# A scan kernel with expert tiles: the first batch's last tiles handed to the second batch, a tile moved in the others, and x times D on TensorE

## The chip, the cores and the metric

The program runs on one core of one Trainium2 chip. The metric is the device time of one execution in microseconds (us), the median over runs.

## What is computed

The input x has 16 batches of 512 tokens with 512 features, float32. Each batch is normalised (xn). One branch is a selective scan with 16 states per feature, the other picks two of eight experts per token and takes the mean of their outputs. The result is x plus the product of the two branches.

```python
x_dbl = einsum('bld,kd->blk', xn, x_proj_w)              # 128 + 16 + 16 columns
delta = softplus(x_dbl[..., :128] @ dt_proj_w.T + dt_proj_b)
dA, dBx = exp(delta * A), delta * B * xn                 # 512 features x 16 states
state = dA_t * state + dBx_t                             # over 512 time steps
y = sum_n(state * C) + xn * D                            # D: one number per feature
all_out = relu(xn @ expert_w[e] + expert_b[e])           # 8 experts
g = silu(mean of the 2 experts with the highest gate)
out = x + y * g
```

## The kernel before

Features lie on the 128 partitions in four groups (dt), time on the free axis. A batch is 64 **units** j, j = 16 dt + n, one for each feature group and state. A unit is: the exp of delta times A on ScalarE into one of three PSUM banks (`da_unit`, L764), the scan on VectorE (L1061), the product of the state with C, and four TensorE transposes that add this product to y in PSUM. In 44 of the 64 units the product is VectorE's (`p_sb`, L1071, added by L1230). In the other 20 it is GpSimd's (`pp_sb`, L548, added by L1247). GpSimd also makes dBx for two units at a time (L537). Since there are three banks, the exp of a unit waits until the product of the unit three before it is done.

The expert branch sorts the rows of a batch by expert into 15 **tiles** of 128 rows, by GpSimd's indirect DMAs to memory (L559). They are issued at the end of the batch before. For a tile, `load_rows` (ScalarE's queue, L793) fetches rows, `turn_rows` (TensorE, L1199) turns them by four transposes, ScalarE copies them out (L779), TensorE multiplies them by the expert's weights (four products L1214 and the bias L1216, into the single bank `z_ps`), and ScalarE takes the relu (L785). The next tile waits until the relu has read `z_ps`. The rest of the chain of a batch are **steps** on another single bank, `proj_ps`, whose users follow one another in a fixed order: Z1 to Z3 and NZ0 (the product that gives delta), and for the next batch NT0 to NT3 (transposes of xn, L1156, copied to xT by L693), NX (the projections, L1164), NK (the counts for the sort, L1184 and L1185), NR and NS.

Everything is placed by tables of unit numbers, and each engine runs its own instructions in this order. `TILE_AT` gives the unit of each tile. Its turn stands 4 units earlier, its copy 1 later, its relu 6 later (7 after a tile at a unit of 16 to 32). Batch 0 has its own table, and so has the last batch. What is queued at a unit on ScalarE is written in the function `batch`. The steps' products on VectorE stand in `FRONT`: the sort's arithmetic (`rank`, L1007 to L1048) at unit 40, which needs NK.

x times D is made by ScalarE: `times_d` writes xD at units 62, 20, 32 and 47 for the four groups, and TensorE adds it by four transposes at n = 1 of each group (L1237).

SyncE issues, in order: the weights of tiles (L405, each waits until its buffer's tile is done), B and C of the next batch written out to memory (`send_bc`, L371, tied to tile 11 in the program, behind the weights of tile 13, which wait for tile 10), the loads that spread them over the partitions (L376), and the load of x of the batch after the next (`load_x`, L361), which also waits for the sort's writes. Batch b's normalisation of x (L623) stands on ScalarE two units into the batch before.

```python
TILE_AT = {j: i for i, j in enumerate((8, 11, 15, 18, 22, 26, 30, 34, 37, 40, 44, 47, 51, 54, 58))}
FIRST_TILE_AT = {17 + (i * 32) // 10: i for i in range(TILES)}
TURN_LEAD = 4
RELU_LAG = 6
XD_AT = {62: 0, 20: 1, 32: 2, 47: 3}
```

Of the kernel before, what the change touches and what calls it, by code (L numbers as in the profile page):

```python
# [25 lines left out]
FIRST_STEPS = {0: "Z1", 9: "Z2", 16: "NT0", 18: "NT1", 21: "NT2", 24: "NT3", 25: "NX0", 27: "NX1", 30: "Z3",  # L26
# [8 lines left out]
FIRST_COPY_AT = {6: "Z1", 15: "Z2", 22: "NT0", 24: "NT1", 27: "NT2", 29: "NT3", 31: "NX0", 34: "NX1", 37: "Z3",  # L35
# [11 lines left out]
XD_AT = {62: 0, 20: 1, 32: 2, 47: 3}  # L47
# [35 lines left out]
def build(nc, x, xw, dw, db, alog, dpar, gw, gb, ew, eb, out):  # L83
# [20 lines left out]
    with ctx:  # L104
        def sb(name, shape, dt=F32):
            return ctx.enter_context(nc.sbuf_tensor(name, shape, dt))
# [507 lines left out]
        def _(act):  # L614
# [224 lines left out]
            times_d(0, 0, 0)  # L839
            act.wait_ge(a_ready, 1)  # L840

            def batch(b, par, pair):
# [4 lines left out]
                for j in range(UNITS):  # L847
                    if j - LOAD_LAG in tiles and tiles[j - LOAD_LAG] + 2 < TILES:
                        load_rows(b, par, tiles[j - LOAD_LAG] + 2)
                    if j in ROWS_AT and nxt:  # L850
# [45 lines left out]
                    if j in XD_AT and XD_AT[j] > 0:  # L896
                        times_d(b, par, XD_AT[j])
                    elif j in XD_AT and nxt:
                        times_d(b + 1, 1 - par, 0)
# [28 lines left out]
        def _(dve):  # L928
# [218 lines left out]
        def _(pe):  # L1147
# [190 lines left out]
```

## Time and profile before

| | |
|---|---|
| runs | 2080.89, 2082.71, 2089.23 us, median 2082.71 |
| profiled execution | 2084.19 us, its span 2082.5 us |
| mean granted TensorE clock | 0.943 |
| busy: TensorE, VectorE, ScalarE, GpSimd | 87, 90, 73, 90% of the span |

The profile is of one execution. Its span is 1.7 us shorter than that execution's time. The first scan starts at 45.8 us, the last at 2061.5. Between the first scans of two batches lie 144.5 us for batch 0, 123.7 to 127.8 for batches 1 to 14, and batch 15 takes 114.7 to its last scan. A busy share is an average over all of this: which engine waits for which is to be read at a place.

### The profile page before, as it was taken

To read this page: it belongs to the slowest core of one execution; us is meant where nothing else is said; L and a number is where in the kernel's file an instruction comes from. 1 tells how busy PE (TensorE), PEld (TensorE's weight loads), DVE (VectorE), ACT (ScalarE), POOL (GpSimd) and SP (SyncE) were. 2 spreads that over 40 slices of the span, in tenths; PEclk is the share of its full clock that TensorE was granted. 3 is DMA by queue.
4 is the path that set the end of the run, shared out by engine and by line. 5 is a ranking of instruction groups with operands and counts; after the bars stand their busy time and mean duration, and the time that the engine had idled before them with its cause. 6 is when DMAs were issued, how large, how long until landed. Compare 5 with 4: busy or idle time off the path is not lost.

```text
span 2082.5 us, 30329 instructions
## 1 busy us (share of the span) xinstructions
PE 1812.1 (87%) x8688; PEld 1189.3 (57%) x8688; DVE 1867.7 (90%) x2596; ACT 1517.1 (73%) x3010; POOL 1866.3 (90%) x1004
## 2 busy tenths in 40 slices
PE   4698998989889798998989989798997989889895
PEld 2465655656556465655656556465655656556563
DVE  4777999898999989999898999989989898999997
ACT  4656768687686867768687696867878677686664
POOL 2958999999899999998999999999998999999996
PEclk8798998999999999998999999999999999999997
DMA  8669899898898979889898997979989898998995
GB/s 312 237 200 367 284 312 356 268 383 260 326 331 275 376 243 384 280 298 351 268 377 261 335 342 257 373 246 384 300 283 362 253 364 277 315 347 272 396 308 143
DMA packets 279350, 640.76 MB, mean 308 GB/s; under 512 B 22272, under 2 KB 22784, under 8 KB 268944
## 3 DMA queue, kind: packets, MB, share of 16 engines
q1 hardware_dynamic: 185776, 446.36, 60.9%
q10 hardware_dynamic: 68832, 125.34, 16.2%
q0 software_dynamic: 24576, 67.13, 11.3%
q8 instruction: 70, 1.15, 0.2%
q14 instruction: 96, 0.79, 0.1%
HBM read 516.58 MB, written 122.16 MB: 307 GB/s over the span
## 4 chain that ended last, share of the span: by engine, by line
PE 34%; ACT 18%; DVE 13%; DMA 13%; issue 13%; POOL 6%; SPq 2%; ACTq 1%; DVEq 0%; POOLq 0%
PE z_ps L1214 17%; DMA xn<-in_x 8%; ACT scan_ps L764 5%; DVE scan_ps L1061 5%; PE y_ps L1230 4%; PE proj_ps L1164 4%; POOL dbx L537 3%; DMA bc_rows<-bc_row 3%; DVE p_sb L1071 3%; DVE h_sb L1061 3%; PE y_ps L1247 2%; PE xt_ps L1199 2%; PE proj_ps L1156 1%; ACT xn L623 1%; ACT tok L635 1%
## 5 line engine op out<-in xcount | busy, mean ns | idle before, releaser
L537 POOL TENSOR_TENSOR dbx<-b_sb,u_sb 128x1024 f32<-128x1024 f32 x512 | 1241.9, 2554 | 73.7 <-DVE u_sb L973 37.8
L1214 PE MATMUL z_ps<-w_sb,xsT 128*128 128x512 f32 x1920 | 913.8, 621 | 47.8 <-ACT r_sb L785 25.0
L1061 DVE TENSOR_TENSOR_SCAN scan_ps<-scan_ps,dbx 128x512 f32<-128x512 f32 x704 | 852.9, 1219 | 90.9 <-ACT scan_ps L764 84.8
L764 ACT ACTIVATE scan_ps<-delta,a_sb 128x512 f32<-128x512 f32 x1024 | 699.0, 687 | 213.0 <-DVE p_sb L1071 196.2
L1214 PEld LDWEIGHTS z_ps<-w_sb,xsT 128*128 128x128 f32 x1920 | 363.8, 200 | 432.4 <-issue 423.0
L1230 PE MATMUL y_ps<-ident,p_sb 128*128 128x128 f32 x2816 | 418.3, 283 | 118.6 <-DVE p_sb L1071 118.3
L1230 PEld LDWEIGHTS y_ps<-ident,p_sb 128*128 128x128 f32 x2816 | 336.1, 145 | 244.3 <-DVE p_sb L1071 153.5
L1071 DVE TENSOR_TENSOR p_sb<-scan_ps,c_sb 128x512 f32<-128x512 f32 x704 | 472.0, 671 | 3.0 <-PE y_ps L1230 3.0
L548 POOL TENSOR_TENSOR pp_sb<-h_sb,c_sb 128x1024 f32<-128x1024 f32 (+1 forms) x192 | 411.5, 2143 | 68.2 <-PE y_ps L1247 48.1
L1061 DVE TENSOR_TENSOR_SCAN h_sb<-scan_ps,dbx 128x512 f32<-128x512 f32 x320 | 387.9, 1212 | 64.3 <-ACT scan_ps L764 59.5
L785 ACT ACTIVATE r_sb<-z_ps 128x512 f32<-128x512 f32 x240 | 141.3, 589 | 100.8 <-PE z_ps L1216 95.0
L1216 PE MATMUL z_ps<-eb_sb,expert_hot 128*128 128x512 f32 x240 | 191.0, 796 | 0.0
L779 ACT ACTIVATE xsT<-xt_ps 128x512 f32<-128x512 f32 x240 | 141.5, 590 | 55.2 <-PE xt_ps L1199 44.2
L1247 PE MATMUL y_ps<-ident,pp_sb 128*128 128x128 f32 x1280 | 179.7, 282 | 0.0
L1199 PE MATMUL xt_ps<-ident,xs 128*128 128x128 f32 x960 | 153.1, 285 | 19.3 <-ACT xsT L779 18.8
L1247 PEld LDWEIGHTS y_ps<-ident,pp_sb 128*128 128x128 f32 x1280 | 154.2, 146 | 9.6 <-issue 6.5
L559 POOL DMA_INDIRECT xs_rows<-xn,row_u x128 | 127.3, 994 | 32.2 <-issue 31.8
L1199 PEld LDWEIGHTS xt_ps<-ident,xs 128*128 128x128 f32 x960 | 117.1, 147 | 34.5 <-issue 34.2
L580 POOL DMA_INDIRECT acc<-ys_rows,row_u x64 | 100.5, 1570 | 16.9 <-issue 11.8
L1164 PE MATMUL proj_ps<-xwg_sb,xT 128*128 128x168 f32 x512 | 90.1, 320 | 1.6 <-ACT xT L693 1.0
L1216 PEld LDWEIGHTS z_ps<-eb_sb,expert_hot 128*128 128x128 f32 x240 | 45.6, 190 | 57.7 <-issue 57.7
L1164 PEld LDWEIGHTS proj_ps<-xwg_sb,xT 128*128 128x128 f32 x512 | 75.5, 193 | 3.7 <-issue 1.1
(134 smaller groups left out, 1437.6 us busy)
## 6 DMA issues: line engine op xcount, KB each, us to landing
w_sb<-in_ew SPq DMA_DIRECT2D x240, 1024.0 KB
b_sb<-bc_rows SPq DMA_DIRECT2D x64, 1024.0 KB, 11.7
ys_rows<-r_sb ACTq DMA_DIRECT2D x240, 256.0 KB
xs<-xs_rows ACTq DMA_DIRECT2D x238, 256.0 KB
c_sb<-bc_rows SPq DMA_DIRECT2D x64, 512.0 KB, 14.1
c_sb<-bc_rows SPq DMA_DIRECT2D x16, 1024.0 KB, 14.9
xo<-in_x SPq DMA_DIRECT2D x64, 256.0 KB, 8.8
out<-acc SPq DMA_DIRECT2D x64, 256.0 KB, 8.8
```

The lines of the kernel that those rows point to most:

```text
L537: nc.gpsimd.tensor_tensor(dbx[:, k % DBX_PAIRS], b_sb[:, 2 * m:2 * m + 2, :], u_sb[:, dt % 2, :].unsqueeze(1).to_broadcast([P, 2, T]), ALU ...
L548: nc.gpsimd.tensor_tensor(pp_sb[:, slot, 0:c], h_sb[:, slot, 0:c], c_sb[:, n:n + c, :], ALU.mult).then_inc(pp_ready, 1)
L764: nc.scalar.activation(scan_ps[:, bank_of(j), :], delta[:, dt % 2, :], ACT.Exp, scale=a_sb[:, dt, n:n + 1]).then_inc(da_ready, 1)
L779: nc.scalar.activation(xsT[:, (par * TILES + i) % 2], xt_ps[:], ACT.Copy).then_inc(xst_ready, 1)
L1061: nc.vector.tensor_tensor_scan(state, bank, dbx[:, j // 2 % DBX_PAIRS, r % 2, :], 0.0, ALU.mult, ALU.add).then_inc(scanned, 1)
L1071: nc.vector.tensor_tensor(p_sb[:, dve_no(0, j) % D_SLOTS, :], scan_ps[:, bank_of(j), :], c_sb[:, n, :], ALU.mult).then_inc(p_ready, 1)
L1164: last = nc.tensor.matmul(proj_ps[:, (tt % 2) * PROJ:(tt % 2 + 1) * PROJ], xT[:, par, c, tt * P:(tt + 1) * P], xwg_sb[:, c, :], start=(c = ...
L1199: last = nc.tensor.matmul(xt_ps[:, c, :], xs[:, slot, c * P:(c + 1) * P], ident[:], start=True, stop=True, is_transpose=True)
L1214: nc.tensor.matmul(z_ps[:], xsT[:, slot, c, :], w_sb[:, i % WRING, c, :], start=(c == 0), stop=False)
L1216: nc.tensor.matmul(z_ps[:], expert_hot[:, par, i:i + 1].to_broadcast([P, P]), eb_sb[:], start=False, stop=True).then_inc(z_done, 1)
L1230: last = nc.tensor.matmul(y[:, tt, :], p_sb[:, slot, tt * P:(tt + 1) * P], ident[:], start=(n == 0 and tt == 0), stop=False, is_transpose= ...
L1247: last = nc.tensor.matmul(y[:, tt, :], pp_sb[:, POOL_QUADS.index(q) % 2, i, tt * P:(tt + 1) * P], ident[:], start=False, stop=(q % NQ == P ...
```

## The change

It has three parts.

1. **Batch 0.** Its tiles stood at units 17, 20, 23, 26, 29, 33, 36, 39, 42, 45, 49, 52, 55, 58, 61. Now they stand at 15, 18, 22, 26, 30, 34, 38, 41, 44, 48, 51, 54, 58, 62, 66. Unit 66 is unit 2 of batch 1, so tile 14 of batch 0 is computed there, and its turn at 62 and the relus of the last two tiles are at 68 and 72. The steps NT2 and NT3 stand one unit earlier, and the first rows for batch 1 are fetched at 61 and 65.
2. **Batches 1 to 14.** Tiles 8, 9 and 11 go from units 37, 40, 47 to 38, 41, 48, with their turns, row loads, copies and relus.
3. **x times D**, in all batches. ScalarE's 64 products are gone. VectorE makes D's diagonals once at the start (`d_diag`, four products), and TensorE multiplies xT by them: four float32 products of 128 x 128 in the place of four transposes.

```diff
-FIRST_STEPS = {0: "Z1", 9: "Z2", 16: "NT0", 18: "NT1", 21: "NT2", 24: "NT3", 25: "NX0", 27: "NX1", 30: "Z3",
+FIRST_STEPS = {0: "Z1", 9: "Z2", 16: "NT0", 18: "NT1", 20: "NT2", 23: "NT3", 25: "NX0", 27: "NX1", 30: "Z3",
-XD_AT = {62: 0, 20: 1, 32: 2, 47: 3}
-TILE_AT = {j: i for i, j in enumerate((8, 11, 15, 18, 22, 26, 30, 34, 37, 40, 44, 47, 51, 54, 58))}
-FIRST_TILE_AT = {17 + (i * 32) // 10: i for i in range(TILES)}
+TILE_AT = {j: i for i, j in enumerate((8, 11, 15, 18, 22, 26, 30, 34, 38, 41, 44, 48, 51, 54, 58))}
+FIRST_TILE_AT = {j: i for i, j in enumerate((15, 18, 22, 26, 30, 34, 38, 41, 44, 48, 51, 54, 58, 62, 66))}
+FIRST_ROWS_AT = (61, 65)
...
+        def tiles_over(b):
+
+            return {j - UNITS: i for j, i in tiles_at(0).items()} if is_second(b) else {}
...
-                    act.wait_ge(xd_ready, from_start((b - 1) * DT))
+                    act.wait_ge(xd_used, from_start((b - 1) * DT))
...
-            def times_d(b, par, dt):
-                act.wait_ge(proj_used, next_step(b, f"NT{dt}") + 1)
-                act.wait_ge(xd_used, b * DT + dt)
-                nc.scalar.activation(xD[:], xT[:, par, dt, :], ACT.Copy,
-                                     scale=dpar_sb[:, dt:dt + 1]).then_inc(xd_ready, 1)
...
             delta_u(0, 0, 0)
+            for dt in range(DT):
+                nc.vector.tensor_scalar(d_diag[:, dt, :], ident[:], dpar_sb[:, dt:dt + 1], None,
+                                        ALU.mult).then_inc(xd_ready, 1)
...
                     for tt in range(TT):
-                        last = nc.tensor.matmul(y[:, tt, :], xD[:, tt * P:(tt + 1) * P], ident[:],
-                                                start=False, stop=False, is_transpose=True,
-                                                skip_group_check=True)
+                        last = nc.tensor.matmul(y[:, tt, :], xT[:, par, dt, tt * P:(tt + 1) * P], d_diag[:, dt, :],
+                                                start=False, stop=False, skip_group_check=True)
...
                     if j in tiles:
                         tile(b, par, tiles[j])
+                    if j in tiles_over(b):
+                        tile(0, 0, tiles_over(b)[j])
```

In a batch such as 1 to 14, TensorE's program from x times D of unit 33 through tile 9 was as follows. L1214 with L1216 is a tile, here tiles 7, 8 and 9; L1199 is a turn, L1184 and L1185 are NK, and L1175 is NR.

```order
L1237 MATMUL y_ps<-ident,xD 128x128 x4
L1214 MATMUL z_ps<-w_sb,xsT 128x512 x4
L1216 MATMUL z_ps<-eb_sb,expert_hot 128x512
L1247 MATMUL y_ps<-ident,pp_sb 128x128 x4
L1199 MATMUL xt_ps<-ident,xs 128x128 x4
L1230 MATMUL y_ps<-ident,p_sb 128x128 x4
L1184 MATMUL proj_ps<-hot,tri 128x64
L1185 MATMUL proj_ps<-hot,ones 128x64
L1214 MATMUL z_ps<-w_sb,xsT 128x512 x4
L1216 MATMUL z_ps<-eb_sb,expert_hot 128x512
L1230 MATMUL y_ps<-ident,p_sb 128x128 x4
L1199 MATMUL xt_ps<-ident,xs 128x128 x4
```

With the change the same stretch reads (x times D is L1246, a tile L1221 and L1223, a turn L1206, NK L1191 and L1192, the transposes of `p_sb` L1237).

```order
L1246 MATMUL y_ps<-d_diag,xT 128x128 x4
L1206 MATMUL xt_ps<-ident,xs 128x128 x4
L1221 MATMUL z_ps<-w_sb,xsT 128x512 x4
L1223 MATMUL z_ps<-eb_sb,expert_hot 128x512
L1255 MATMUL y_ps<-ident,pp_sb 128x128 x4
L1237 MATMUL y_ps<-ident,p_sb 128x128 x4
L1191 MATMUL proj_ps<-hot,tri 128x64
L1192 MATMUL proj_ps<-hot,ones 128x64
L1206 MATMUL xt_ps<-ident,xs 128x128 x4
L1237 MATMUL y_ps<-ident,p_sb 128x128 x4
L1221 MATMUL z_ps<-w_sb,xsT 128x512 x4
L1223 MATMUL z_ps<-eb_sb,expert_hot 128x512
```

The turn of tile 8 moved ahead of tile 7, the turn of tile 9 moved behind NK, and between NK and tile 8 there are now this turn and the transposes of one more unit.

ScalarE's program from unit 41 of the same batches was as follows (L745 copies delta of Z3, L764 is the exp of a unit, L779 a tile's copy, L785 a relu, here that of tile 8, L772 and L811 work for the output).

```order
L745 ACTIVATE delta<-proj_ps 128x512
L779 ACTIVATE xsT<-xt_ps 128x512
L772 ACTIVATE s_sb<-y_ps 128x4x128
L764 ACTIVATE scan_ps<-delta,a_sb 128x512 x2
L785 ACTIVATE r_sb<-z_ps 128x512
L811 ACTIVATE y_ps<-acc 128x512
L764 ACTIVATE scan_ps<-delta,a_sb 128x512
```

With the change it reads (delta L756, exp L769, a tile's copy L784, the relu L790).

```order
L756 ACTIVATE delta<-proj_ps 128x512
L777 ACTIVATE s_sb<-y_ps 128x4x128
L769 ACTIVATE scan_ps<-delta,a_sb 128x512
L798 DMA xs<-xs_rows 128x512
L784 ACTIVATE xsT<-xt_ps 128x512
L769 ACTIVATE scan_ps<-delta,a_sb 128x512
L816 ACTIVATE y_ps<-acc 128x512
L769 ACTIVATE scan_ps<-delta,a_sb 128x512
L790 ACTIVATE r_sb<-z_ps 128x512
```

The copy for tile 9 stands behind one exp more, and the relu of tile 8 behind three exps where it stood behind two.

## Rows read from the trace of the kernel before

**Rows 1.** Windows (PE, PEld, DVE, ACT, POOL; clock): units 24-40 of batches 0, 7; batch 7.

```profile
93.20:137.30 44.10, 39.59 (x190) 26.07 (x189) 27.46 (x44) 22.52 (x47) 25.85 (x12) 1.00 0.56 185
985.60:1021.10 35.50, 33.92 (x184) 24.11 (x182) 29.21 (x48) 23.87 (x49) 34.02 (x17) 1.00 0.77 241
940.70:1067.10 126.40, 112.37 (x551) 74.10 (x549) 116.02 (x161) 94.92 (x190) 118.51 (x62) 0.96 0.91 317
```

**Rows 2.** Waits of batch 7 (VectorE) and of the whole span (ScalarE).

```profile
DVE h_sb L1061 <- ACT scan_ps L764: 5.0, 2, 2.8
ACT xn L623 <- DMA xn<-in_x: 24.5, 12, 3.7
```

**Rows 3.** Timeline of SyncE's queue, end of batch 0.

```profile
167.01 0.53 SPq L371 DMA_DIRECT2D bc_rows<-bc_row  x1
172.96 0.36 SPq L376 DMA_DIRECT2D b_sb<-bc_rows  x1
181.46 0.39 SPq L361 DMA_DIRECT2D xn<-in_x  x1
```

**Rows 4.** Timeline, batch 0 into 1: tile 10's bias, normalising x.

```profile
164.71 0.80 PE L1216 MATMUL z_ps<-eb_sb,expert_hot 128*128 128x512 f32 x1
193.21 0.63 ACT L623 ACTIVATE xn<-xn 128x512 f32<-128x512 f32 x1 [2.36 <-DMA xn<-in_x]
```

**Rows 5.** Timeline of TensorE in batch 6, tiles 7 and 8.

```profile
886.35 0.60 PE L1237 MATMUL y_ps<-ident,xD 128*128 128x128 f32 x4
886.79 3.60 PE L1214 MATMUL z_ps<-w_sb,xsT 128*128 128x512 f32 x8
889.82 0.80 PE L1216 MATMUL z_ps<-eb_sb,expert_hot 128*128 128x512 f32 x1
...
893.77 0.43 PE L1184 MATMUL proj_ps<-hot,tri 128*128 128x64 f32 x2 [1.84 <-ACT delta L745]
894.04 0.53 PE L1185 MATMUL proj_ps<-hot,ones 128*128 128x64 f32 x2
894.37 5.24 PE L1214 MATMUL z_ps<-w_sb,xsT 128*128 128x512 f32 x8
```

**Rows 6.** Timeline of ScalarE there: relu of tile 7, delta of Z3.

```profile
891.17 0.58 ACT L785 ACTIVATE r_sb<-z_ps 128x512 f32<-128x512 f32 x1
...
893.14 0.58 ACT L745 ACTIVATE delta<-proj_ps 128x512 f32<-128x512 f32 x1
```

**Rows 7.** Timeline of VectorE there: the product of unit 40.

```profile
898.80 0.68 DVE L1071 TENSOR_TENSOR p_sb<-scan_ps,c_sb 128x512 f32<-128x512 f32 x1
```

**Rows 8.** Relu of tile 12 on ScalarE in batches 6 and 7.

```profile
925.17 0.60 ACT L785 ACTIVATE r_sb<-z_ps 128x512 f32<-128x512 f32 x1 [0.48 <-PE z_ps L1216]
...
1051.64 0.58 ACT L785 ACTIVATE r_sb<-z_ps 128x512 f32<-128x512 f32 x1
```

**Rows 9.** TensorE in batch 7: NK, tile 9, the bias product of tile 12.

```profile
1021.33 0.43 PE L1184 MATMUL proj_ps<-hot,tri 128*128 128x64 f32 x2 [1.81 <-ACT delta L745]
...
1026.49 3.67 PE L1214 MATMUL z_ps<-w_sb,xsT 128*128 128x512 f32 x8
...
1050.19 0.80 PE L1216 MATMUL z_ps<-eb_sb,expert_hot 128*128 128x512 f32 x1
```

**Rows 10.** Chain that ended last: tile 8's first and last long case.

```profile
269.47 5.19 PE z_ps L1214 x8
...
1775.24 5.02 PE z_ps L1214 x8
```

**Rows 11.** Window: inside tile 8 of batch 6.

```profile
894.10:897.60 3.50, 3.50 (x7) 1.73 (x7) 3.33 (x18) 1.79 (x4) 3.50 (x2) 0.51 1.02 355
```

**Rows 12.** TensorE: the projections of batch 6, and NT behind unit 17 of batch 7.

```profile
865.45 1.39 PE L1164 MATMUL proj_ps<-xwg_sb,xT 128*128 128x168 f32 x8
...
981.29 0.66 PE L1156 MATMUL proj_ps<-ident,xn 128*128 128x128 f32 x4 [1.01 <-ACT xT L693]
```

**Rows 13.** Timeline of VectorE before the first scan: the sort's arithmetic.

```profile
42.68 0.29 DVE L1007 TENSOR_TENSOR_SCAN proj_ps<-seg,proj_ps 128x64 f32<-128x64 f32 x1 [2.38 <-PE proj_ps L1185]
```

More of the change, by code:

```diff
@@ L34 @@
            46: "NR", 48: "NS", 51: "NZ0"}
-FIRST_COPY_AT = {6: "Z1", 15: "Z2", 22: "NT0", 24: "NT1", 27: "NT2", 29: "NT3", 31: "NX0", 34: "NX1", 37: "Z3",
+FIRST_COPY_AT = {6: "Z1", 15: "Z2", 22: "NT0", 24: "NT1", 26: "NT2", 28: "NT3", 31: "NX0", 34: "NX1", 37: "Z3",
                  46: "NR", 48: "NS", 51: "NZ0"}
@@ L162, in build @@
         u_sb = sb("u_sb", [P, 2, T])
-        xD = sb("xD", [P, T])
+        d_diag = sb("d_diag", [P, DT, P])
         tok = sb("tok", [P, TT, PROJ])
@@ L281, in tiles_at, with turns_over @@
             return FIRST_TILE_AT if is_first(b) else LAST_TILE_AT if is_last(b) else TILE_AT
+        def tiles_over(b):
+            return {j - UNITS: i for j, i in tiles_at(0).items()} if is_second(b) else {}
+        def turns_over(b):
+            return {j - UNITS: i for j, i in turns_at(0).items()} if is_second(b) else {}
         def turns_at(b):
@@ L297, in copies_at, with rows_at @@
             return FIRST_COPY_AT if is_first(b) else COPY_AT
+        def rows_at(b):
+            return FIRST_ROWS_AT if is_first(b) else ROWS_AT
         def deltas_at(b):
@@ L838, in _ @@
             keep_delta(0, 0)
-            times_d(0, 0, 0)
             act.wait_ge(a_ready, 1)
@@ L849, in batch @@
                         load_rows(b, par, tiles[j - LOAD_LAG] + 2)
-                    if j in ROWS_AT and nxt:
-                        load_rows(b + 1, 1 - par, ROWS_AT.index(j))
+                    if j in rows_at(b) and nxt:
+                        load_rows(b + 1, 1 - par, rows_at(b).index(j))
+                    if is_second(b) and j + UNITS in rows_at(0):
+                        load_rows(b, par, rows_at(0).index(j + UNITS))
                     if j - STORE_LAG in relus:
@@ L895, in batch @@
                         keep_delta(b, int(name[1]))
[L896 to L899, printed above, removed]
                     if j - EVAC_LAG in tiles:
                         keep_turned(b, par, tiles[j - EVAC_LAG])
+                    if j - EVAC_LAG in tiles_over(b):
+                        keep_turned(0, 0, tiles_over(b)[j - EVAC_LAG])
                     if j in relus:
@@ L1217, in tile, with add_y @@
                                  start=False, stop=True).then_inc(z_done, 1)
-            def add_y(b, j):
+            def add_y(b, par, j):
                 dt, n = j // N, j % N
@@ L1234, in add_y @@
                 if n == XD_ADD_AT:
-                    pe.wait_ge(xd_ready, k + 1)
+                    pe.wait_ge(proj_used, next_step(b, f"NT{dt}") + 1)
+                    if is_first(b):
+                        pe.wait_ge(xd_ready, DT)
                     for tt in range(TT):
-                        last = nc.tensor.matmul(y[:, tt, :], xD[:, tt * P:(tt + 1) * P], ident[:],
-                                                start=False, stop=False, is_transpose=True,
-                                                skip_group_check=True)
+                        last = nc.tensor.matmul(y[:, tt, :], xT[:, par, dt, tt * P:(tt + 1) * P], d_diag[:, dt, :],
+                                                start=False, stop=False, skip_group_check=True)
                     last.then_inc(xd_used, 1)
@@ L1283, in batch @@
                         turn_rows(b, par, pair, turns[j])
+                    if j in turns_over(b):
+                        turn_rows(0, 0, 0, turns_over(b)[j])
                     if j in tiles:
                         tile(b, par, tiles[j])
+                    if j in tiles_over(b):
+                        tile(0, 0, tiles_over(b)[j])
                     if on_dve(j):
-                        add_y(b, j)
+                        add_y(b, par, j)
                     if j % QUAD == 2:
```

## Prediction

> **What bounds the kernel now.** I read the windows of whole batches first, since the program repeats 14 times with nearly the same picture. In batch 7 no engine is alone the bound: of 126.4 us VectorE is busy 116.0, GpSimd 118.5, TensorE 112.4, ScalarE 94.9 [rows 1]. VectorE runs the scans that everything waits for, so the time is VectorE's work plus its waits. Those waits, 10.4 us in this batch, are in good part for exps of ScalarE; the longest of these, 2.8 us, is at the exp of unit 38, behind a row load that waits for a turn [rows 2]. The second view is the chain that ended last. It shows tile 8 at 5.0 to 5.2 us in eight of the 14 middle batches, where other tiles take 3.4 [rows 10]. The window inside such a tile shows a granted clock of 0.51, so half of it and more runs at 1.2 GHz [rows 11]. The third is ScalarE's wait for x of the batch after the next, 12 times, 24.5 us in all [rows 2]: whatever a batch gains before that load must also bring the load forward. The fourth is batch 0. Its units 24 to 40 take 44.1 us against 35.5 in batch 7, with VectorE busy only 27.5 of them and TensorE 39.6 [rows 1]: its tiles are packed too tightly there.
>
> **Batch 0.** The new table is, from unit 22 to 41, the table of the other batches. I therefore give units 24 to 40 batch 7's time: 44.1 - 35.5 = 8.6 us less [rows 1]. The end of the batch sheds part of two tiles; I take 2.5 us for it (an estimate between nothing and one tile of 3.6 us). So scans reach batch 1 about 11 us earlier. Not all of it is kept, because two units later ScalarE needs x of batch 2. Before, that x landed at 193.2, and ScalarE had already waited 2.4 us [rows 4]. Its load stands in SyncE's queue behind the writing out of B and C at 167.0, the first load of B at 173.0, and is issued at 181.5 [rows 3]. The write goes out when tile 10 is done, 165.5 [rows 4]. Tile 10 moves from unit 49 to 51, against a gain of 8.6 us ahead of it and with TensorE less behind than before; two units are some 4 us (126.4 / 64 each, [rows 1]). I put it at about 159. Behind it come 6.0 us for the write and 20.3 from there to x being in place (193.21 - 172.96, [rows 3, 4]), so x would be there at 185.3, 7.9 us earlier. SyncE's loads between the two also wait for VectorE and GpSimd to leave their buffers, and I take 2 us off for that. The kept gain is **6 us** (3 at the least that I expect, 11 at most, where the load is never waited for).
>
> **x times D.** Four transposes take 0.44 us (886.35 to 886.79, [rows 5]). The trace has no float32 product of 128 columns in the place of one, so I bound it. The product is two passes in the records: NK's product of 64 columns, two records, takes 0.27 us (893.77 to 894.04, [rows 5]), so four take 1.08, and more columns can't be quicker by these rows. A quarter of a tile's eight records of 512 columns gives 3.60 / 4 = 0.90 [rows 5]. Eight records of 168 columns take 1.39 [rows 12]. So the four cost 0.90 to 1.39, and I take 1.14, near NK's and between it and the 168 columns: **+0.7 us** each (bounds +0.46 and +0.95). They cannot be free: 0.27 for a product of 64 columns is above the 0.11 of a transpose of 128.
>
> Of the four places a batch, x times D at unit 1 falls in TensorE's idle time at the start, and that at 17 is covered by the 1.01 us that TensorE waits right behind it for the copy of xT [rows 12]. Were that cover gone they would add 0.7 each. Those at 33 and 49 are not covered. ScalarE's removed products are worth nothing by themselves: it is idle a quarter of the batch [rows 1] and at these places waits for VectorE's products. The four diagonals lie in the 2.38 us that VectorE waits before the first sort [rows 13].
>
> **Around NK, batches 1 to 14.** The wait at the exp of 38 goes away, since the row load is one unit later. I give nothing for it. The sort's arithmetic on VectorE needs NK, and NK started at 893.77 because it waited for the copy of delta at 893.14 [rows 5, 6], which stands on ScalarE behind the relu of tile 7 (891.17) and some 2 us of work. That relu waits for tile 7, whose bias product ends at 890.62 (889.82 + 0.80, [rows 5]). With +0.7 for unit 33 it ends at 891.32, later than the old relu. So NK moves by **+0.2**, and VectorE only waits for it elsewhere.
>
> Between NK and tile 8 now stand tile 9's turn and the transposes of one more unit, 0.88 together. Tile 8 ends at NK + 0.6 + 0.9 + 3.7 = 5.2 at full clock. Its relu now stands behind the exp of 43, which waits for the product of unit 40. That ended at 899.48 (898.80 + 0.68, [rows 7]), NK + 5.7. Add 0.6 for this exp and 0.6 for the relu: tile 9 starts at NK + 6.9. It was NK + 5.16 (1026.49 - 1021.33, [rows 9]). Some 0.87 of transposes and NR that followed it now lie in this wait, so tile 10 comes 0.9 later. The x times D at 49 adds 0.7. Tile 12 is then 0.2 + 0.9 + 0.7 = 1.8 later. Its bias product ended at 1050.99 [rows 9], and its relu, ahead of the exp of 57, started at 1051.64 [rows 8]: 0.65 of cover. What is left is 1.15 on the scan of 57, in each of the six batches with full clock: **+6.9**.
>
> In the eight batches with the slow tile 8, tile 8 itself held its relu, so the new order costs less, 0.3 in place of 0.9. They have no cover: the relu of tile 12 waited for TensorE [rows 8]. But they are mostly followed by the wait for x, whose load is moved only by NK and tile 10, 0.2 + 0.3 = 0.5: 8 x 0.5 = **+4**.
>
> **Last batch.** Its table is unchanged, and TensorE is close to the bound; x times D at 33 and 49 adds **+1.4**.
>
> **Sum.** -6 + 6.9 + 4 + 1.4 = +6.3 us. The profiled execution took 2084.19 (span 2082.5), 1.5 above the median. From the median 2082.7 this gives **2089**, from the profiled one 2090.5.
>
> **Rivals.**
> - *Nothing comes through.* The shifts of a fraction of a microsecond fall in waits that I took for filled, and the wait for x eats batch 0's gain as well: 2081 to 2085. For it speak the 24.5 us of waits for x [rows 2], against it that they are not in every batch.
> - *Faster.* The write of B and C goes out at 156 rather than 159, x lands at about 182, and batch 0's 11 us are kept whole; the shifts at NK hide. 2082.7 - 11 = 2072, or 2070 with some of ScalarE's freed time. The place is the load of x of batch 2; it decides if x lands before the scans want it. For it speaks the width of the gap in [rows 1]; against it that ScalarE already waited 2.4 us for this x [rows 4].
> - *Slower by the clock.* Tile 7's end and tile 8's start were 894.37 - 890.62 = 3.75 us apart [rows 5], filled with transposes and waiting, and eight batches of 14 then had TensorE at half clock. The change makes this gap 0.3 longer (+0.9 of turn and transposes, +0.2 for NK, -0.7 as tile 7 ends later), and in all 14 the clock may fall. Such a batch reaches the relu of tile 12 at NK + 31.40 (925.17 - 893.77) where the other needs 30.31 (1051.64 - 1021.33) [rows 5, 8, 9]: 1.1 x 6 = 6.6 more, **2096**. It decides if more than four of the six fall. The Trainium skill, page "TensorE: Matmul & The Clock Gate", Part 4, says that transposes do not count as TensorE being busy for its clock. By that rule, which rows 5 and 11 bear out, this rival is real, and the sum would be 2096 rather than 2089.
> - *Slower by the price.* x times D costs the upper bound, +0.95: 0.25 more at NK and at 49, 14 times, 7 us: **2096**. The same page's section "Terms" calls transpose mode four times faster for float32. By it four products would be 4 x 0.44 = 1.76 us and the sum some 17 us more, 2106; no row here shows a product that dear.
>
> **Chances.** The forecast 0.44, its own range 2080 to 2098 (half of the batch terms, or a load of x that gains only 3 us and x times D above 0.7). Nothing comes through 0.10, faster 0.22, slower by the clock 0.13, by the price 0.11. A measurement of this kernel tells about 0.5%, 10.4 us: faster is under 2072.3, slower over 2093.1. Slower is 0.13 + 0.11 and 0.10 of the forecast's own upper end, 0.34; faster 0.22; same 0.44. The range 2070 to 2104 takes in the faster rival at its edge and both slower ones, nearly together.
>
> **What would show each step.** Batch 0's units 24 to 40 at about 35.5 us, x of batch 2 landing at 185 to 188, still waited for by ScalarE. x times D: start to next start 1.1 us. NK still behind the copy of delta, by a wait of about 2 us, and no wait at the exp of 38, but VectorE waiting the same time in sum before the sort. Tile 9 at NK + 6.9. Granted clock at tile 8: 0.5 in eight batches or so. I am wrong if VectorE's waits between units 33 and 41 shrink, since then the order around NK was worth something, or if the period of batches 1 to 14 falls below 125.6 on average, or if x for batch 2 lands before 183.

## The result, and the profile after

The changed kernel's median is 2075.7 us, that of the kernel before in the same comparison 2086.1 (eight runs each): the ratio is 0.9955, 95% interval 0.9937 to 0.9973, so 9.4 us faster (5.6 to 13.1). I had forecast 2089, slower than the kernel before; only the range held. One run of the change, at more than twice the time of all others, is left out of the ratio; without it the median is 2074.4.

The profiled execution has a span of 2071.5 us against 2082.5. Windows of the changed kernel, first units 24 to 40 of batch 0, then batch 7; the columns are those of [rows 1].

```profile
91.00:125.40 34.40, 33.89 (x184) 24.12 (x182) 27.68 (x45) 20.86 (x43) 29.80 (x14) 1.00 0.54 185
933.40:1058.80 125.40, 112.65 (x568) 74.98 (x566) 116.55 (x161) 92.67 (x186) 119.35 (x62) 0.97 0.91 314
```

Batch 0's crowded stretch took 34.4 us, 1.1 less than the 35.5 of the forecast. What it brought was again cut short by x of batch 2. SyncE's queue at the end of batch 0, and ScalarE's normalisation of that x:

```profile
158.71 0.55 SPq L382 DMA_DIRECT2D bc_rows<-bc_row  x1
168.16 0.35 SPq L387 DMA_DIRECT2D b_sb<-bc_rows  x1
...
171.68 0.42 SPq L372 DMA_DIRECT2D xn<-in_x  x1
```

```profile
187.64 0.63 ACT L634 ACTIVATE xn<-xn 128x512 f32<-128x512 f32 x1 [10.50 <-DMA xn<-in_x]
```

B and C went out at 158.7 (forecast 159), x was there at 187.6 (forecast 185 to 188, before 193.2 [rows 4]), and ScalarE waited 10.5 us for it. From the first scan to that of batch 2 the trace has 263.9 us against 269.9 before: the forecast's 6.

The 13 batches 2 to 14 are where the forecast failed. They took 1623.2 us together (310.1 to 1933.3) against 1631.2. By scans, the mean of each stretch over these batches:

| units | 0-8 | 8-16 | 16-24 | 24-32 | 32-40 | 40-48 | 48-56 | 56-64 |
|---|---|---|---|---|---|---|---|---|
| before | 14.7 | 15.3 | 13.3 | 17.4 | 18.05 | 18.0 | 13.3 | 15.5 |
| after | 14.2 | 15.2 | 13.3 | 17.4 | 16.9 | 18.8 | 13.3 | 15.8 |

The losses that I forecast are in units 40 to 48 and 56 to 64, 1.1 us a batch together. Against them stand 1.1 us that units 32 to 40 gained, and 0.5 in units 0 to 8, where the wait for x is. So in these two traces the first two cancel: the scan of unit 57 comes 50.9 us after that of unit 32 in both, as a mean over the 13 batches, and 6.9 of the 8.0 us are less waiting for x. The last batch took 117.4 us to its last scan against 114.6. I had forecast 1.4 more; this stretch is 114.5 to 119.5 us in the other runs' traces, with x times D at its old place too (119.5 in e7), so single traces don't tell what the change adds there.

TensorE of the changed kernel in batch 6, x times D of unit 33, tile 7, NK and tile 8:

```profile
878.71 1.06 PE L1246 MATMUL y_ps<-d_diag,xT 128*128 128x128 f32 x8
879.61 0.60 PE L1206 MATMUL xt_ps<-ident,xs 128*128 128x128 f32 x4
880.04 3.60 PE L1221 MATMUL z_ps<-w_sb,xsT 128*128 128x512 f32 x8
883.08 0.79 PE L1223 MATMUL z_ps<-eb_sb,expert_hot 128*128 128x512 f32 x1
...
886.34 0.43 PE L1191 MATMUL proj_ps<-hot,tri 128*128 128x64 f32 x2 [1.59 <-ACT delta L756]
...
887.71 3.60 PE L1221 MATMUL z_ps<-w_sb,xsT 128*128 128x512 f32 x8
890.74 0.80 PE L1223 MATMUL z_ps<-eb_sb,expert_hot 128*128 128x512 f32 x1
```

The window of tile 8 there, its clock in the third column from the right (1.00), and the bias product of tile 8 in the kernel before:

```profile
887.71:890.74 3.03, 3.03 (x10) 1.36 (x9) 2.84 (x17) 1.70 (x3) 2.97 (x2) 1.00 0.79 303
```

```profile
899.05 0.80 PE L1216 MATMUL z_ps<-eb_sb,expert_hot 128*128 128x512 f32 x1
```

Two things are to be read against [rows 5]. From tile 7's start to NK it is 6.3 us (886.34 - 880.04), before 7.0 (893.77 - 886.79): NK got nearer, where I had moved it 0.2 away. And tile 8 takes 3.0 us to its bias product, before 4.7 in this batch (899.05 - 894.37). No batch of the changed kernel has a slow tile 8; before, eight of 14 had one [rows 10]. x times D takes 0.90 us, 0.46 more than the transposes, which is the lower bound I gave.

One sentence ahead of the prediction is wrong: the turn of tile 8 did not move ahead of tile 7, it stood there already. In batch 6 of the kernel before it ran at 885.48, tile 7 at 886.79.

### The profile page after: what moved, and what is told of

The parts are those of the page before. It is cut to its first block, busy times and chain, and to the rows that moved or that the text cites. A ratio compares the mean times of both kernels' runs of the same rounds, so it can differ in the third digit from the quotient of the medians.

```text
span 2071.5 us, 30721 instructions
## 1 busy us (share of the span) xinstructions
PE 1829.8 (88%) x8944; PEld 1215.3 (59%) x8944; DVE 1874.0 (90%) x2600; ACT 1482.9 (72%) x2946; POOL 1864.6 (90%) x1004
## 3 DMA queue, kind: packets, MB, share of 16 engines
q10 hardware_dynamic: 68832, 125.34, 16.5%
## 4 chain that ended last, share of the span: by engine, by line
PE 40%; ACT 16%; DMA 13%; issue 11%; DVE 11%; POOL 7%; SPq 2%; ACTq 0%; DVEq 0%; POOLq 0%
PE z_ps L1221 20%; DMA xn<-in_x 6%; PE y_ps L1237 5%; ACT scan_ps L769 4%; POOL dbx L548 4%; PE proj_ps L1171 4%; DVE scan_ps L1065 3%; DMA bc_rows<-bc_row 3%; DMA b_sb<-bc_rows 3%; PE y_ps L1255 3%; DVE p_sb L1075 2%; PE xt_ps L1206 2%; DVE h_sb L1065 2%; ACT r_sb L790 1%; PE z_ps L1223 1%
## 5 line engine op out<-in xcount | busy, mean ns | idle before, releaser
L1221 PE MATMUL z_ps<-w_sb,xsT 128*128 128x512 f32 x1920 | 902.1, 614 | 34.7 <-issue 17.1
L769 ACT ACTIVATE scan_ps<-delta,a_sb 128x512 f32<-128x512 f32 x1024 | 699.7, 686 | 282.1 <-DVE p_sb L1075 262.1
L1221 PEld LDWEIGHTS z_ps<-w_sb,xsT 128*128 128x128 f32 x1920 | 359.8, 198 | 412.0 <-issue 410.4
L1237 PE MATMUL y_ps<-ident,p_sb 128*128 128x128 f32 x2816 | 416.5, 283 | 108.9 <-DVE p_sb L1075 108.4
L559 POOL TENSOR_TENSOR pp_sb<-h_sb,c_sb 128x1024 f32<-128x1024 f32 (+1 forms) x192 | 418.1, 2178 | 57.4 <-PE y_ps L1255 34.7
L1237 PEld LDWEIGHTS y_ps<-ident,p_sb 128*128 128x128 f32 x2816 | 334.2, 145 | 228.4 <-DVE p_sb L1075 135.1
L790 ACT ACTIVATE r_sb<-z_ps 128x512 f32<-128x512 f32 x240 | 141.7, 590 | 70.2 <-PE z_ps L1223 69.6
L784 ACT ACTIVATE xsT<-xt_ps 128x512 f32<-128x512 f32 x240 | 141.7, 591 | 70.1 <-PE xt_ps L1206 51.9
L1223 PE MATMUL z_ps<-eb_sb,expert_hot 128*128 128x512 f32 x240 | 191.0, 796 | 0.0
L1206 PE MATMUL xt_ps<-ident,xs 128*128 128x128 f32 x960 | 152.2, 283 | 21.3 <-ACT xsT L784 20.8
L1255 PEld LDWEIGHTS y_ps<-ident,pp_sb 128*128 128x128 f32 x1280 | 155.3, 147 | 10.6 <-issue 6.9
L1206 PEld LDWEIGHTS xt_ps<-ident,xs 128*128 128x128 f32 x960 | 117.3, 147 | 41.7 <-issue 39.8
L591 POOL DMA_INDIRECT acc<-ys_rows,row_u x64 | 100.5, 1570 | 16.9 <-issue 12.1
L1223 PEld LDWEIGHTS z_ps<-eb_sb,expert_hot 128*128 128x128 f32 x240 | 45.6, 190 | 57.7 <-issue 57.7
```

Of the source, the lines that this page charges most:

```text
L559: nc.gpsimd.tensor_tensor(pp_sb[:, slot, 0:c], h_sb[:, slot, 0:c], c_sb[:, n:n + c, :], ALU.mult).then_inc(pp_ready, 1)
L769: nc.scalar.activation(scan_ps[:, bank_of(j), :], delta[:, dt % 2, :], ACT.Exp, scale=a_sb[:, dt, n:n + 1]).then_inc(da_ready, 1)
L790: nc.scalar.activation(r_sb[:, slot], z_ps[:], ACT.Relu, scale=0.5).then_inc(r_ready, 1)
L1206: last = nc.tensor.matmul(xt_ps[:, c, :], xs[:, slot, c * P:(c + 1) * P], ident[:], start=True, stop=True, is_transpose=True)
L1221: nc.tensor.matmul(z_ps[:], xsT[:, slot, c, :], w_sb[:, i % WRING, c, :], start=(c == 0), stop=False)
L1223: nc.tensor.matmul(z_ps[:], expert_hot[:, par, i:i + 1].to_broadcast([P, P]), eb_sb[:], start=False, stop=True).then_inc(z_done, 1)
```

## The experiments

Each ratio is to the kernel before on the same chip. e1 to e4, e5 to e8, e9 to e12 and e13 to e16 ran on four different chips, so runs of different groups are compared through their ratios. "NK" is the time from the scan of unit 32 to NK in the middle batches, 1 to 14 (the median), "slow" the number of the 14 middle batches whose tile 8 had the half clock in the profiled execution.

| run | ratio (95%) | NK | slow |
|---|---|---|---|
| before | 1 | 18.3 | 8 |
| the change | 0.9955 (0.9937-0.9973) | 18.1 | 0 |
| e1 x times D alone | 1.0051 (1.0033-1.0069) | 18.8 | 9 |
| e2 tiles alone | 0.9906 (0.9885-0.9928) | 17.7 | 0 |
| e3 batch 0 alone | 0.9967 (0.9954-0.9979) | 18.3 | 5 |
| e4 all but x times D | 0.9876 (0.9852-0.9901) | 17.7 | 1 |
| e5 row load behind tile 8 late | 1.0019 (0.9998-1.0040) | 18.3 | 7 |
| e6 tile 8 alone | 1.0049 (1.0030-1.0067) | 18.3 | 8 |
| e7 tiles 8 and 9 | 0.9911 (0.9887-0.9935) | 17.7 | 0 |
| e8 turn 9 behind NK, both loads late | 0.9880 (0.9855-0.9905) | 17.7 | 1 |
| e9 both row loads late | 0.9879 (0.9851-0.9907) | 17.7 | 0 |
| e10 e8 and batch 0 | 0.9856 (0.9826-0.9886) | 17.7 | 0 |
| e11 the change, x times D at n = 4 | 0.9931 (0.9905-0.9957) | 17.2 | 0 |
| e12 e10, x times D on TensorE at n = 4 | 0.9918 (0.9889-0.9946) | 17.2 | 0 |
| e13 row load behind tile 9 late | 0.9927 (0.9898-0.9955) | 17.9-18.3 | 3 |
| e14 the change, x times D at n = 1, 1, 4, 4 | 0.9862 (0.9831-0.9893) | 17.2 | 0 |
| e15 e9, batch 0, x times D as in e14 | 0.9811 (0.9783-0.9840) | 17.2 | 0 |
| e16 the change without x times D | 0.9853 (0.9822-0.9885) | 17.2 | 0 |

**One part at a time (e1 to e4).** Each starts from the changed kernel and sets the other parts back to the code of before. What is left in e2, against the kernel before (its tables; the rest of its edit has no effect with them):

```diff
-TILE_AT = {j: i for i, j in enumerate((8, 11, 15, 18, 22, 26, 30, 34, 37, 40, 44, 47, 51, 54, 58))}
+TILE_AT = {j: i for i, j in enumerate((8, 11, 15, 18, 22, 26, 30, 34, 38, 41, 44, 48, 51, 54, 58))}
 FIRST_TILE_AT = {17 + (i * 32) // 10: i for i in range(TILES)}
...
 ROWS_AT = (61, 63)
+FIRST_ROWS_AT = (61, 63)
```

> x times D by TensorE alone, both tile tables as before. In the trace of the changed kernel the four float32 products took 0.89 us against 0.44 for the transposes. Theory A (the moved tiles are what keeps the clock up at tile 8): this kernel still has tile 8 at half clock in about half of its batches, and is 0 to 5 us slower than before, from 0.45 us more at units 33 and 49. Theory B (the real products at unit 33 keep the clock up): no batch has a slow tile 8, 3 to 6 us faster than before.

> Tiles 8, 9 and 11 of the middle batches one unit later, the rest as before. Theory A: no slow tile 8 in any batch, units 32 to 40 take 16.9 us instead of 18.0, 3 to 6 us faster than before. Theory B: slow tile 8 in half of the batches or more, 0 to 5 us slower than before.

> Batch 0's tables alone, with its last tile in batch 1; x times D and the other batches as before. Both theories: batches 0 and 1 together 6 us shorter than before (270 to 264), as in the trace of the changed kernel, 6 us faster in all. If the first batch brings nothing lasting, because the wait for x later swallows it, no difference.

> Both tables new, x times D as before by ScalarE and transposes. Theory A: slow tile 8 nowhere, 9 to 12 us faster than before, at least as fast as the full change. Theory B: slow tile 8 in half of the batches, about 4 to 6 us faster than before, all of it from batch 0.

x times D alone costs 10.6 us (0.5% of 2086), the moved tiles alone give 19.6, batch 0 alone 6.9. Without x times D the change gives 25.9, which is the sum of the two within their intervals. So the change is a gain of 26 us with a loss of 16.5 in it. Theory A (the moved tiles keep the clock up) stands and B falls: e1 has nine slow tiles 8, e2 none. But e1 lost more than the 0 to 5 us expected of it, e2 gained more than 3 to 6 and e4 more than 9 to 12: the clock was not all.

**What in the moved tiles (e5 to e9, e13).** e6 and e7 shorten the list of moved tiles:

```diff
-TILE_AT = {j: i for i, j in enumerate((8, 11, 15, 18, 22, 26, 30, 34, 37, 40, 44, 47, 51, 54, 58))}
+TILE_AT = {j: i for i, j in enumerate((8, 11, 15, 18, 22, 26, 30, 34, 38, 40, 44, 47, 51, 54, 58))}  # e6
+TILE_AT = {j: i for i, j in enumerate((8, 11, 15, 18, 22, 26, 30, 34, 38, 41, 44, 47, 51, 54, 58))}  # e7
```

e5, e9 and e13 leave all tiles and turns alone and issue row loads one unit later on ScalarE, here with (37,) for e5, (37, 40) for e9 and (40,) for e13:

```diff
-                    if j - LOAD_LAG in tiles and tiles[j - LOAD_LAG] + 2 < TILES:
+                    late = {u + 2: tiles[u] for u in (37, 40) if u in tiles} if tiles is TILE_AT else {}
+                    if j in late:
+                        load_rows(b, par, late[j] + 2)
+                    if (j - LOAD_LAG in tiles and tiles[j - LOAD_LAG] + 2 < TILES
+                            and tiles[j - LOAD_LAG] not in ([tiles[u] for u in (37, 40) if u in tiles] if tiles is TILE_AT else [])):
                         load_rows(b, par, tiles[j - LOAD_LAG] + 2)
```

e8 is e9 with the turn of tile 9 at 37, behind NK:

```diff
-TURN_AHEAD = {30: 2}
+TURN_AHEAD = {30: 2, 40: -1}
```

> The kernel before, with one thing changed in batches 1 to 14: the row load queued behind tile 8 is issued one unit later on ScalarE (39 instead of 38), all tiles and turns at their old places. If the wait at the exp of unit 38 cost time by keeping ScalarE late (theory C), the relu of tile 7 starts when tile 7 ends, NK 0.5 us sooner, and the kernel is about 7 us faster. If nothing hangs on this wait, as my prediction had it, no difference. Tile 8 is still slow in some batches under both.

> The kernel before with tile 8 alone one unit later (38), its turn at 34; tile 9's turn stays ahead of NK. Between NK and tile 8 stand only the transposes of unit 38. Theory C gives the same 7 us as for the row load, since this load is moved with the tile. If the moved turn of tile 9 is what keeps the clock up, tile 8 is still slow in about half of the batches and the gain stays at 5 to 8 us; if the transposes of one unit suffice, it is never slow and the gain is 10 us or more.

> The kernel before with tiles 8 and 9 one unit later and tile 11 left at 47. Tile 9's turn stands behind NK. Expected: tile 8 never slow, 15 to 20 us faster, as with all three tiles. If tile 11's place matters, it is 2 us or more away from that.

> The kernel before with all tiles at their old places, but tile 9's turn behind NK (unit 37) and the row loads behind tiles 8 and 9 one unit later on ScalarE. If work of TensorE between NK and tile 8 keeps the clock up, tile 8 is never slow and the gain is 7 us from the row load and some 8 us from the clock. If it is only where tile 8 stands, tile 8 is slow in half of the batches and the gain is 7 us or less.

> The kernel before, with the row loads behind tiles 8 and 9 one unit later (39 and 42 on ScalarE), and the turn of tile 9 left ahead of NK. The one at 42 then no longer stands ahead of the copy of delta that NK waits for. If that load is what held NK, NK comes at 17.7 us after the scan of unit 32 as in the run with the turn behind NK, not at 18.3. If the turn behind NK is what keeps the clock up, tile 8 is still slow in several batches and the gain is 5 to 10 us; if the earlier NK alone does it, tile 8 is never slow and the gain is 20 us or more.

> The kernel before, with only the row load behind tile 9 one unit later (42 instead of 41 on ScalarE); the one behind tile 8 stays at 38. If this load alone held the copy of delta and NK, NK comes at 17.7 after the scan of unit 32, tile 8 is never slow and the gain is some 25 us, as with both loads. If the wait at the exp of 38 is a second hold in series, NK comes at 18.1 or later (relu of tile 7 still 0.5 late, only 0.2 won), and the gain is between 0 and 15 us, by how often tile 8 is slow.

e5 gave nothing, as the prediction had it: the wait at the exp of 38 goes, the scan of unit 40 comes 1.6 us sooner, and nearly all of it (1.5) is waited for again by unit 48. Theory C fell there. The wait is this one in the kernel before, batch 6: the row load behind tile 8 waits for the turn of tile 8 (885.48 + 0.60), and ScalarE sits idle behind it.

```profile
885.48 0.60 PE L1199 MATMUL xt_ps<-ident,xs 128*128 128x128 f32 x4
886.11 0.33 ACTq L793 DMA_DIRECT2D xs<-xs_rows  x1
886.48 0.73 ACTq L801 DMA_DIRECT2D ys_rows<-r_sb  x1
887.25 0.63 ACT L723 ACTIVATE u_sb<-u_sb 128x512 f32<-128x512 f32 x1 [2.58 <-issue]
```

With it the relu of tile 7 starts 0.3 to 0.6 us after tile 7 ends; in e5 it starts 0.04 after. But NK is no sooner, and e5's trace shows what else holds it. ScalarE in e5, batch 7, from the relu of tile 7 to the copy of delta, and then TensorE at the same time, tile 7's bias product and the turn of tile 9 (L1203):

```profile
1017.23 0.60 ACT L785 ACTIVATE r_sb<-z_ps 128x512 f32<-128x512 f32 x1 [1.44 <-PE z_ps L1220]
1017.73 0.68 ACT L764 ACTIVATE scan_ps<-delta,a_sb 128x512 f32<-128x512 f32 x1
1018.10 0.33 ACTq L793 DMA_DIRECT2D xs<-xs_rows  x1
1018.48 0.46 ACTq L801 DMA_DIRECT2D ys_rows<-r_sb  x1
1018.99 0.50 ACT L736 ACTIVATE hot<-iota,topf 128x9 f32<-128x9 f32 x2 [0.57 <-issue]
1019.52 0.26 ACT L741 ACTIVATE hot<-hot 128x72 f32<-128x72 f32 x1
1019.69 0.58 ACT L745 ACTIVATE delta<-proj_ps 128x512 f32<-128x512 f32 x1
```

```profile
1016.39 0.80 PE L1220 MATMUL z_ps<-eb_sb,expert_hot 128*128 128x512 f32 x1
1017.03 0.60 PE L1251 MATMUL y_ps<-ident,pp_sb 128*128 128x128 f32 x4
1017.47 0.60 PE L1203 MATMUL xt_ps<-ident,xs 128*128 128x128 f32 x4
```

The row load at 1018.10 is the one behind tile 9, at unit 41. It is issued 0.03 us after tile 9's turn ends (1017.47 + 0.60), since it overwrites the rows that this turn reads. (In the kernel before the same load was issued 0.03 us after this turn too, at 891.53 in batch 6, but there the late relu left only some 0.25 us of it to be seen.) It stands on ScalarE ahead of the copy of delta at unit 41. e9 takes it behind that copy. The same stretch of ScalarE in e9, and TensorE there:

```profile
1004.78 0.60 ACT L785 ACTIVATE r_sb<-z_ps 128x512 f32<-128x512 f32 x1 [1.43 <-PE z_ps L1220]
1005.27 0.68 ACT L764 ACTIVATE scan_ps<-delta,a_sb 128x512 f32<-128x512 f32 x1
1005.41 0.33 ACTq L801 DMA_DIRECT2D ys_rows<-r_sb  x1
1005.89 0.49 ACT L736 ACTIVATE hot<-iota,topf 128x9 f32<-128x9 f32 x2
1006.41 0.26 ACT L741 ACTIVATE hot<-hot 128x72 f32<-128x72 f32 x1
1006.58 0.58 ACT L745 ACTIVATE delta<-proj_ps 128x512 f32<-128x512 f32 x1
1006.64 0.33 ACTq L793 DMA_DIRECT2D xs<-xs_rows  x1
```

```profile
1003.94 0.80 PE L1220 MATMUL z_ps<-eb_sb,expert_hot 128*128 128x512 f32 x1
...
1007.21 0.43 PE L1188 MATMUL proj_ps<-hot,tri 128*128 128x64 f32 x2 [1.16 <-ACT delta L745]
1007.48 0.39 PE L1189 MATMUL proj_ps<-hot,ones 128*128 128x64 f32 x2
1007.70 3.65 PE L1218 MATMUL z_ps<-w_sb,xsT 128*128 128x512 f32 x8
1010.79 0.80 PE L1220 MATMUL z_ps<-eb_sb,expert_hot 128*128 128x512 f32 x1
```

From the relu of tile 7 to the copy of delta it is 1.80 us instead of 2.46, and NK is 0.65 sooner. No tile is moved in e9, and it alone is 25.2 us faster than the kernel before. e8, which has the turn behind NK too, is no faster than e9, and its 25 us are well over the 15 expected of it. So the turn behind NK, on which e8's expectation was built, is not the cause; it only came with the load.

e13 shows that there were two holds, one behind the other. With the load behind tile 9 late but that behind tile 8 at its old place, the wait at the exp of 38 keeps ScalarE late past the end of tile 7, the relu is some 0.5 late, and NK comes at 17.9 to 18.3. It gives 15 us, 10 less than both. e5 takes away the first hold alone and gives nothing.

e6 is slower by 10 us, where a gain was expected: only the first hold is gone (the load behind tile 9 is still at 41), and tile 8 is now behind the transposes of one unit more. In its batches with a fast tile 8 the scan of unit 57 comes 51.5 us after that of 32, before 50.3, which is the kind of loss that I had forecast for the change.

**The clock.** What the runs share is the time from tile 7's end to NK, and the share of slow tiles 8 goes with it. It was 3.12 to 3.27 us in before, e1, e3, e5 and e6: 37 of their 70 middle batches have a slow tile 8. It was 2.46 to 2.65 in the change, e2, e4, e7 to e12 and e14 to e16: 2 of 168. The two are both at the upper end, 2.65. In e13 it was 2.68 to 3.06: 3 of 14, at 2.94 and more. In the changed kernel 1.59 us of it TensorE is idle, before 1.81 to 1.96, in e15 0.27. The time from tile 7's end to tile 8's start, on which I had built the clock rival, does not tell them apart: 3.75 us before [rows 5], 3.84 in the change (887.71 - 883.08 - 0.79), 4.1 in the batches of e6. e9 is the cleanest case: TensorE's instructions stand there in the order of before, only 0.65 us of its idle time ahead of NK is gone, and of eight slow tiles none is left. The rest is a count of what goes together, over one trace of each kernel; why a batch at 3.1 us has the slow tile and the next one has not stays open. Nor is tile 8 the only place at half clock: around unit 7 both kernels have it in every one of the middle batches or nearly so. In batch 7 of the kernel before, then of the changed one:

```profile
955.60:962.40 6.80, 5.53 (x10) 2.93 (x11) 6.76 (x9) 6.74 (x17) 5.84 (x4) 0.50 1.03 392
945.10:951.80 6.70, 4.94 (x12) 2.97 (x13) 6.64 (x9) 6.70 (x15) 6.70 (x3) 0.50 1.03 405
```

**Batch 0 and the parts together (e10).** e8 with batch 0's new tables.

> The tile 9 turn behind NK with the two late row loads, all tiles of batches 1 to 14 at their old places, plus batch 0's new tables; x times D as before. The parts add: 25 us from the turn and 7 from batch 0, about 2054. If the wait for x swallows batch 0's gain, about 2060.

2054.9, as the sum had it; by the ratio it gains 30 us of the sum's 32. (Its batches 0 and 1 take 261.4 us, in e3 262.4.)

**The place of x times D (e11, e12, e14 to e16).** e11 and e14 are the change with the one constant below; e12 and e15 have it on top of the tables of e10, and e15 has the turn of tile 9 at its old place. e16 drops the products, so y lacks the term.

```diff
-XD_ADD_AT = 1
+XD_ADD_AT = 4                # e11, e12
+XD_ADD_AT = (1, 1, 4, 4)     # e14, e15, taken by dt
```

> The full change, with the products of x times D at n = 4 of each group (units 4, 20, 36, 52) instead of n = 1. At 36 they stand behind tile 7 in the 1.6 us in which TensorE waits for NK's input, at 52 behind tile 12. If x times D costs because at 33 and 49 it lies ahead of tiles 7 and 12, which the relus and the scans wait for, most of its 15 us come back: 2058 to 2065. If it costs by TensorE's work as such, nothing comes back: 2073 to 2078.

> Batch 0's new tables, the turn of tile 9 behind NK with the late row loads, old tile places in batches 1 to 14, and x times D on TensorE at n = 4. If the place of x times D is all that made it cost, as fast as the same kernel with x times D on ScalarE (within 4 us). If it still costs, 5 to 12 us slower than that.

> The full change, with x times D on TensorE at n = 1 for the first two feature groups (units 1 and 17) and n = 4 for the other two (36 and 52). Against the full change with n = 4 everywhere, units 24 to 32 go back from 18.3 to 17.4 us in each batch: about 12 us faster than that, 2055 to 2061. If the loss at unit 20 was hidden anyway, no difference to n = 4 everywhere.

> Batch 0's new tables, the tiles and turns of batches 1 to 14 at their old places, the two row loads one unit later, x times D on TensorE at n = 1, 1, 4, 4. If all parts add: faster than the same with x times D on ScalarE by up to 5 us, 2046 to 2054. If the moved tiles of the change are needed with it, slower than 2058.

> The full change without x times D at all: neither ScalarE nor TensorE makes it, and y lacks this term. Against the full change it shows what the products cost in all. If 0.45 us more than the transposes at two places a batch is the whole of it, it is some 25 to 30 us faster than the full change (two times 0.9 us at units 33 and 49 in 14 batches), 2046 to 2052. If ScalarE's freed time was also worth something, it is 2059 less 10 to 12 us or below.

At n = 4 for all groups NK comes 0.9 us sooner (17.2 for 18.1), but units 24 to 32 take 18.3 us for 17.4. The cover at unit 17 is not there at 20: behind unit 17 TensorE waits for the copy of xT, 1.46 us in e11, which has no products there, and 0.56 in e14. Here are this wait in e11 and in e14 (batch 7):

```profile
968.67 0.66 PE L1163 MATMUL proj_ps<-ident,xn 128*128 128x128 f32 x4 [1.46 <-ACT xT L704]
...
964.79 0.66 PE L1163 MATMUL proj_ps<-ident,xn 128*128 128x128 f32 x4 [0.56 <-ACT xT L704]
```

With n = 4 only for the last two groups both are right. TensorE in e14, batch 7:

```profile
1001.56 0.60 PE L1237 MATMUL y_ps<-ident,p_sb 128*128 128x128 f32 x4
1002.00 1.06 PE L1246 MATMUL y_ps<-d_diag,xT 128*128 128x128 f32 x8
1003.75 0.43 PE L1191 MATMUL proj_ps<-hot,tri 128*128 128x64 f32 x2 [0.70 <-ACT delta L756]
1004.02 0.39 PE L1192 MATMUL proj_ps<-hot,ones 128*128 128x64 f32 x2
```

The products lie in the idle time ahead of NK, which is down from 1.59 to 0.70. e14 is as fast as e16, which has no x times D at all (0.9862 and 0.9853): there the products cost nothing that can be measured, though with intervals of 0.3% each a cost of a few microseconds would not be seen. The expectations for e11 and e12 missed (2071 for 2058 to 2065, 2068 for 2059 or less), because unit 20 had not been thought of; e15 mends it. e16 is a little above the 2046 to 2052 expected. e15 is the fastest, 2045.4 us, 0.9811 of the kernel before and about 30 us faster than the change, with no tile of batches 1 to 14 moved.

## Why the prediction was wrong

- **Batch 0, -6.** Right in size, and in every link but two that cancel: 34.4 us for units 24 to 40, B and C out at 158.7, x at 187.6. The write took 9.5 us rather than 6, and what is behind it 19.5 rather than the 22.3 I allowed; that these two met is luck. Alone the part measures -6.9 (e3).
- **x times D, +0.7 each at 33 and 49.** The mechanism was right and the size was not: 0.46 more. I took NK's product of 64 columns, 0.27 us, for a floor under one of 128. It stood right behind idle time [rows 5], and in a row of four a product of 128 takes 0.22. The quarter of a tile, 0.90, was exact. In time, x times D costs 10.6 us alone (e1) and 16.5 on top of the rest; the stretches say 0.9 a batch (units 32 to 40, 0.45, and 56 to 64, 0.4), and the rest is waiting for x, 6 us over the batches 2 to 14 in the change and 2.5 in e4.
- **"So NK moves by +0.2."** This step failed: NK moved by -0.2. I followed the copy of delta back to the relu of tile 7 and "some 2 us of work" and did not look at what the work was. A row load stood in it that waited for tile 9's turn, and the relu itself was late by the wait at the exp of 38, to which I gave nothing. Both are row loads, and both moved with their tiles. In the change tile 7 ends 0.46 later by x times D, its relu stands where it stood (15.7 us after the scan of 32), since it no longer is 0.5 late, and the work between the relu and the copy takes 1.80 us where it took 2.05. So NK came 0.65 sooner by the moved tiles (17.7, e2) and 0.45 later by x times D, 0.2 sooner in sum, as measured from the scan of unit 32. Giving nothing for the wait at 38 was right for it alone (e5) and wrong beside the other (e9 over e13, 10 us).
- **Tile 9 and tile 12 later, +6.9.** The mechanism was right. Tile 9 does start at NK + 6.9, in the change as in e2. Tile 12 starts at 45.3 us after the scan of unit 32 in the change, at 44.2 in the six batches with full clock before: 1.1 later rather than 1.8. With NK at -0.2 and x times D at 0.46 in place of 0.7 my own sum gives this 1.1 (-0.2 + 0.9 + 0.45). Less the cover, the scan of 57 comes at 50.9 for 50.3: a loss of 0.6 in each, 3.4 in six, where I had 6.9. Without x times D (e2) it comes at 50.0, and there is no loss.
- **The eight batches with the slow tile 8, +4, and the clock.** This step failed too, and hangs on the one about NK, since the slow tile goes with a late NK: my sum kept the eight slow batches slow, and none of them is slow in the change. There the scan of 57 came at 51.5, now it comes at 50.9 as in all others. The seven such batches among 2 to 14 gain 0.6 each where I had a loss of 0.5, which makes up for the six that lose. Less waiting for x at the start of the batch, 6.9 us, is the rest. That it comes from the slow tiles is likely but not shown: in the trace of before, 12 of the 13 us of these waits follow a batch with a slow tile 8. (The wait is counted as what units 0 to 8 take above their shortest, 13.7 us.) Over the six traces with three or more slow tiles 8 it is 1.1 us after a slow one (37 batches) and 0.3 after another (41). The rival "slower by the clock" had the sign wrong. I counted the gap between two tiles; what the slow tile goes with is the time to NK. In e2 the scan of unit 57 comes at 50.0 us after that of 32; before, 51.5 in a batch with slow tile 8 and 50.3 in one without. Batches 2 to 14 had seven of the one kind and six of the other: 7 x 1.5 + 6 x 0.3 = 12.3 of the 17.5 us that these batches are shorter in e2, and 4.9 is less waiting for x.
- **The nearest number.** The rival "faster", 2072, is nearest to the result, but not by its mechanism: it wanted B and C out at 156, x at 182 and all 11 us of batch 0 kept, and the trace has 158.7, 187.6 and 6. The forecast's own range, 2080 to 2098, missed; that the wide one held, because this rival was in it, is luck.
- **The signs of being wrong.** The time from the scan of unit 33 to that of 41 did shrink, from 20.5 to 20.2 us, and this sign was right. A mean period under 125.6 us for batches 1 to 14 could tell nothing: it is 125.5 after, and was 125.5 before. x of batch 2 was not in place before 183.
- **The Trainium skill's rules.** The page "TensorE: Matmul & The Clock Gate", Part 4, says that transposes do not count as TensorE being busy for its clock. I wrote that rows 5 and 11 bear this out; they show a half clock behind a stretch of transposes and waiting in one batch, and the same stretch stands in the six batches that have none. No run here contradicts the rule, and none singles it out: e8 and e9 differ by a turn ahead of or behind NK, and have one slow tile 8 and none. The factor of four for float32 transposes in its section "Terms" is not what this trace shows: 0.90 against 0.44, a factor of 2.

Left open: why the waits for x are 13 us over batches 2 to 14 before and 2.3 to 12 in the other traces, beyond their going with the slow tile 8. The load is the last of a chain on SyncE whose time varies from batch to batch (15.9 to 18.5 us from its issue to the normalisation before), and single executions don't settle how much of it is the kernel's.

## What to carry to other kernels

When an instruction is late, list everything that its engine issues between it and the last thing known to be on time, DMA issues too, and ask of each what it waits for. A load queued ahead of a copy can hold a whole chain (0.65 us at NK here), and a table that moves "a tile" moves its loads too. Two holds in series hide each other: taking the first away showed nothing (e5), taking the second away 15 of the 25 us (e13). And before an operation is moved to another engine, find the idle time there that it can lie in: the same products cost some 20 us ahead of two tiles (the change over e16) and nothing measurable where TensorE waited for NK's input (e14).

## What the runs showed of the hardware

Tile 8 ran at half clock in about half of the batches of one and the same instruction order, within one execution. The five kernels with 3.1 us from tile 7's end to NK had it in 37 of 70 batches, those with 2.5 in 2 of 168. A float32 product of 128 x 128 by 128 columns took 0.22 us in a row of four, a transpose of the same size 0.11.
